# A mixture-of-experts layer: tiles of 128 rows with the weights moving, the hidden rows turned, and row loads ahead of the weights in three buffers

### What does this kernel compute?

```python
def _L0_ffn_ref(hidden_states, Wr, br, W1, W2):      # H=256, FFN=1024, 8 experts
    x = hidden_states.reshape(-1, h)                 # 4096 tokens
    route = jax.nn.sigmoid(x @ Wr + br)
    max_prob = jnp.max(route, axis=1, keepdims=True)
    max_ind = jnp.argmax(route, axis=1)
    out = jnp.zeros_like(x)
    for e in range(n_experts):
        mask = (max_ind == e)[:, None].astype(x.dtype)
        y = jax.nn.gelu(x @ W1[e], approximate=False) @ W2[e]
        out = out + mask * y
    out = out * max_prob
    return out.reshape(b, s, h)

x = x + jnp.tanh(g_xattn[0]) * _L0_xattn_ref(_layernorm(x), ctx_1024, ctx_1024, mask, ...)
x = x + jnp.tanh(g_ffn[0]) * _L0_ffn_ref(_layernorm(x), Wr, br, W1, W2)
```

### What was edited?

In tiles of 128 rows the first layer has the normalized rows as its stationary operand and 512 columns of the weights moving, so that the hidden rows come out as rows by features. After the gelu, TensorE turns them in eight transposes into the T banks, from where the high copy and the low subtraction read. TensorE's order in the step of such a tile is new, and the steps of ScalarE and VectorE are reordered there. The rows have three buffers, and the row load of tile k+1 stands ahead of the weight loads in the queue. Tiles of 256 rows keep their products.

```diff
+NG = 3
...
+        self.singles = sum(tile_halves(i) == 1 for i in range(k))
...
-        g_sb = [sb(f"g{i}", [P, 2, ROW], f32) for i in range(2)]
+        g_sb = [sb(f"g{i}", [P, 2, ROW], f32) for i in range(NG)]
...
+        def turned_hidden(u):
+
+            return HB[2 + u][:].rearrange("p (f n) -> p f n", n=HT)
...
@@ -1207,23 +1214,24 @@
                     load_weights(sp, 1, a)
 
                 def load_rows(a):
-                    wait(sp, s["o_ready"], a.v_before)
+                    wait(sp, s["o_ready"], Tile(a.k - NG + 1).v0 if a.k >= NG else 0)
                     r = sp.value_load(tab[0:1, 0, a.k:a.k + 1], min_val=0, max_val=BINS - a.w)
-                    sp.dma_start(g_sb[a.h][:, 0:a.n], bins[bass.ds(r, a.w), :].rearrange("(n p) c -> p n c", p=P))\
-                      .then_inc(g_in[a.h], 16)
+                    sp.dma_start(g_sb[a.k % NG][:, 0:a.n], bins[bass.ds(r, a.w), :].rearrange("(n p) c -> p n c", p=P))\
+                      .then_inc(g_in[a.k % NG], 16)
 
                 tiles = [Tile(k) for k in range(NT)]
                 load_rows(tiles[0])
                 load_w2(tiles[0])
                 load_w1(tiles[1])
                 load_w1(tiles[2])
+                load_rows(tiles[1])
                 load_w2(tiles[1])
-                load_rows(tiles[1])
+                load_rows(tiles[2])
                 for k in range(2, NT):
                     if k + 1 < NT:
+                        load_rows(tiles[k + 1])
                         load_w1(tiles[k + 1])
                     load_w2(tiles[k])
-                    load_rows(tiles[k])
 
             @blk.gpsimd
             def _(pool):
@@ -1268,8 +1276,13 @@
                     act.activation(h_f[u][:], HB[u][:], ACT.Gelu).then_inc(s["gelu_done"], 1)
                     if u == 0:
                         wait(act, s["y_done"], a.v_before)
-                    act.wait_ge(s["gelu_done"], a.u0 + u + 1)
-                    act.copy(unit_of(h_h, a, u), h_f[u][:].rearrange("p (f n) -> p f n", n=a.w)).then_inc(s["h_hi"], 1)
+                    if a.n == 2:
+                        act.wait_ge(s["gelu_done"], a.u0 + u + 1)
+                        act.copy(unit_of(h_h, a, u), h_f[u][:].rearrange("p (f n) -> p f n", n=a.w)).then_inc(s["h_hi"], 1)
+
+                def hidden_high(a, u):
+                    act.wait_ge(s["hT_done"], 2 * a.singles + u + 1)
+                    act.copy(unit_of(h_h, a, u), turned_hidden(u)).then_inc(s["h_hi"], 1)
 
                 def step(w, a, b):
                     if a is None and w is not None:
@@ -1278,9 +1291,15 @@
                     if a is not None:
                         rows_high(a)
                         w2_high(a)
+                    if a is not None and a.n == 1:
+                        for u in range(a.nu):
+                            hidden(a, u)
                     if w is not None:
                         w1_high(w)
-                    if a is not None:
+                    if a is not None and a.n == 1:
+                        for u in range(a.nu):
+                            hidden_high(a, u)
+                    if a is not None and a.n == 2:
                         for u in range(a.nu):
                             hidden(a, u)
 
@@ -1300,17 +1319,18 @@
                        .then_inc(s["w2_ready"], 1)
 
                 def normalize(a):
-                    dve.wait_ge(g_in[a.h], 16 * (a.m + 1))
+                    dve.wait_ge(g_in[a.k % NG], 16 * (a.k // NG + 1))
                     wait(dve, s["xeT_done"], a.k)
-                    g = g_sb[a.h]
+                    g = g_sb[a.k % NG]
                     for t in range(a.n):
                         dve.tensor_scalar(xe[:, t, :], g[:, t, 0:H], g[:, t, C_MEAN:C_MEAN + 1],
                                           g[:, t, C_RSTD:C_RSTD + 1], ALU.subtract, ALU.mult).then_inc(s["xe_ready"], 1)
 
                 def hidden_low(a, u):
                     dve.wait_ge(s["h_hi"], a.u0 + u + 1)
-                    dve.tensor_tensor(unit_of(h_l, a, u), h_f[u][:].rearrange("p (f n) -> p f n", n=a.w),
-                                      unit_of(h_h, a, u).bitcast(f32), ALU.subtract).then_inc(s["h_ready"], 1)
+                    z = turned_hidden(u) if a.n == 1 else h_f[u][:].rearrange("p (f n) -> p f n", n=a.w)
+                    dve.tensor_tensor(unit_of(h_l, a, u), z, unit_of(h_h, a, u).bitcast(f32), ALU.subtract)\
+                       .then_inc(s["h_ready"], 1)
 
                 def rows_low(a):
                     dve.wait_ge(s["xeT_hi"], a.k + 1)
@@ -1318,7 +1338,7 @@
                        .then_inc(s["xeT_ready"], 1)
 
                 def output(b, t):
-                    g = g_sb[b.h]
+                    g = g_sb[b.k % NG]
                     if t == 0:
                         wait(dve, osc[b.h], 16 * b.s0)
                         dve.tensor_copy(o_idx[b.h][:, 0:b.n], g[:, 0:b.n, C_ID])
@@ -1331,6 +1351,16 @@
                         rows_low(a)
                     if b is not None:
                         output(b, 0)
+                    if a is not None and a.n == 1:
+                        if w is not None:
+                            normalize(w)
+                        w2_low(a)
+                        hidden_low(a, 0)
+                        hidden_low(a, 1)
+                        output(b, 1)
+                        if w is not None:
+                            w1_low(w)
+                        return
                     if a is not None:
                         w2_low(a)
                     if b is not None and b.n == 2:
@@ -1365,6 +1395,8 @@
                         pe.wait_ge(s["xeT_ready"], a.k + 1)
                         pe.wait_ge(s["w1_ready"], w1_count(a))
                     wait(pe, s["gelu_done"], a.bank_free(u))
+                    if a.k and tile_halves(a.k - 1) == 1 and u >= 2:
+                        pe.wait_ge(s["h_ready"], Tile(a.k - 1).u0 + u - 1)
                     for f in unit(a, u):
                         z = slice(f * P, (f + 1) * P)
                         o = (f - unit(a, u).start) * a.w
@@ -1374,9 +1406,29 @@
                             mm = pe.matmul(HB[u][:, o:o + a.w], l, r, start=(n == 0), stop=(n == len(terms) - 1))
                     mm.then_inc(s["l1_done"], 1)
 
+                def first_layer_rows(a, u):
+
+                    if u == 0:
+                        pe.wait_ge(s["xeT_ready"], a.k + 1)
+                        pe.wait_ge(s["w1_ready"], w1_count(a))
+                    wait(pe, s["gelu_done"], a.bank_free(u))
+                    z = slice(u * F // 2, (u + 1) * F // 2)
+                    terms = [(xx[:, c, 0:HT], w[:, c, z]) for c in range(HC) for w, xx in
+                             ((w1_h[a.h], xeT_h), (w1_l[a.h], xeT_h), (w1_h[a.h], xeT_l))]
+                    for n, (l, r) in enumerate(terms):
+                        mm = pe.matmul(HB[u][:], l, r, start=(n == 0), stop=(n == len(terms) - 1))
+                    mm.then_inc(s["l1_done"], 1)
+
+                def turn_hidden(a, u):
+                    pe.wait_ge(s["gelu_done"], max(a.u0 + u + 1, a.bank_free(2 + u)))
+                    for f in range(FC // 2):
+                        mm = pe.transpose(turned_hidden(u)[:, f, :], h_f[u][:, f * P:(f + 1) * P], identf[:])
+                    mm.then_inc(s["hT_done"], 1)
+
                 def second_layer(b, t, chunks):
+                    if chunks[0] == 0:
+                        wait(pe, s["o_ready"], b.v0 if t or b.k == 0 or tile_halves(b.k - 1) == 1 else b.v0 - 1)
                     if t == 0 and chunks[0] == 0:
-                        wait(pe, s["o_ready"], b.v0)
                         pe.wait_ge(s["w2_ready"], b.k + 1)
                     z = slice(t * P, (t + 1) * P)
                     each = FC // b.nu
@@ -1389,9 +1441,24 @@
                     if chunks[-1] == FC - 1:
                         mm.then_inc(s["y_done"], 1)
 
+                def step_single(a, b):
+                    second_layer(b, 0, range(0, FC - 3))
+                    turn(a)
+                    second_layer(b, 0, range(FC - 3, FC))
+                    for u in range(2):
+                        first_layer_rows(a, u)
+                    second_layer(b, 1, range(0, 4))
+                    turn_hidden(a, 0)
+                    second_layer(b, 1, range(4, 6))
+                    turn_hidden(a, 1)
+                    second_layer(b, 1, range(6, FC))
+
                 def step(w, a, b):
-                    lead = 0 if b is None else FC - 2 if b.n == 2 else 2
-                    if b is not None:
+                    if a is not None and a.n == 1:
+                        step_single(a, b)
+                        return
+                    lead = 0 if b is None or b.n == 1 else FC - 2
+                    if lead:
                         second_layer(b, 0, range(0, lead))
                     if a is not None:
                         turn(a)
```

(7 more changed lines are left out.)

### Where does the old version spend its time?

The page is one execution under the profiler, slowest core; times in us unless marked ns, Lnnn a source line. Parts: engine busy times, 40 slices in busy tenths (PEclk is TensorE's granted clock), DMA queues, the critical chain, the costliest instruction groups (busy, mean ns, idle before and its releaser), DMA issues.

```text
span 529.0 us, 9208 instructions
## 1 busy us (share of the span) xinstructions
PE 458.1 (87%) x3314; PEld 366.0 (69%) x3314; DVE 391.1 (74%) x704; ACT 306.6 (58%) x471; POOL 183.5 (35%) x193
## 2 busy tenths in 40 slices
PE   4798998989898988850299999999999999999993
PEld 3344554454545453530289999999999999999993
DVE  3857979797968787777277787778877787787761
ACT  3446655555545523310387776877768777686760
POOL 6592161646371634226002422123221242212311
PEclk9979999999999989895589999999999999999997
DMA  6354121213020202012796657867677666776400
GB/s 179 127 193 123 31 71 50 90 52 101 1 90 1 81 1 81 20 61 81 264 317 207 228 184 247 269 226 230 195 245 273 213 220 197 253 268 201 132 21 21
DMA packets 56333, 77.30 MB, mean 146 GB/s; under 512 B 9162, under 2 KB 47179, under 8 KB 56288
## 3 DMA queue, kind: packets, MB, share of 16 engines
q1 hardware_dynamic: 52272, 65.51, 38.8%
q0 software_dynamic: 4016, 11.20, 5.9%
HBM read 65.50 MB, written 11.77 MB: 146 GB/s over the span
## 4 chain that ended last, share of the span: by engine, by line
PE 44%; DMA 2%; DVE 2%; ACT 2%; issue 1%; SPq 1%; POOL 0%; POOLq 0%
PE O L1387 20%; PE S L1374 15%; PE T L1374 8%; DMA g<-bins 2%; DVE h_l L1312 1%; PE X L1360 1%; ACT h_h L1272 1%; ACT h_f L1268 1%; DVE w_l L1294 0%; POOL out L1237 0%; DVE xe L1307 0%; SPq L285 0%; SPq L1211 0%; SPq L284 0%; DVE o L1326 0%
## 5 line engine op out<-in xcount | busy, mean ns | idle before, releaser
L1237 POOL DMA_INDIRECT out<-o,o_idx x39 | 64.6, 1657 | 209.7 <-DVE o L1326 168.8
L1387 PE MATMUL O<-w_h,h_h 128*128 128x256 f32 x312 | 91.8, 294 | 1.9 <-DVE h_l L1312 1.3
L1387 PE MATMUL O<-w_h,h_l 128*128 128x256 f32 x312 | 88.2, 283 | 0.0
L1387 PE MATMUL O<-w_l,h_h 128*128 128x256 f32 x312 | 88.2, 283 | 0.0
L1374 PE MATMUL S<-xeT_h,w_h 128*128 128x256 f32 (+1 forms) x240 | 67.8, 283 | 2.1 <-DVE xeT_l L1317 2.1
L1374 PE MATMUL S<-xeT_l,w_h 128*128 128x256 f32 (+1 forms) x240 | 68.1, 284 | 0.0
L1374 PE MATMUL S<-xeT_h,w_l 128*128 128x256 f32 (+1 forms) x240 | 68.0, 283 | 0.0
L1312 DVE TENSOR_TENSOR h_l<-h_f,h_h 128x512 fp32r<-128x512 f32 x78 | 51.9, 688 | 21.0 <-ACT h_h L1272 21.0
L1299 DVE TENSOR_TENSOR w_l<-w_raw,w_h 128x2048 fp32r<-128x2048 f32 x23 | 52.7, 2289 | 15.1 <-ACT w_h L1259 15.1
L1387 PEld LDWEIGHTS O<-w_h,h_h 128*128 128x128 f32 x312 | 59.4, 190 | 4.5 <-DVE h_l L1312 2.9
L729 DVE TENSOR_REDUCE smax<-S 128x8 f32<-128x512 f32 x64 | 41.6, 684 | 27.7 <-PE S L1000 27.7
(11 more groups left out here) (202 smaller groups left out, 1050.0 us busy)
## 6 DMA issues: line engine op xcount, KB each, us to landing
w_raw<-W SPq DMA_DIRECT2D x46, 1024.0 KB, 6.7
g<-bins SPq DMA_DIRECT2D x16, 260.0 KB, 2.8
xt<-x SPq DMA_DIRECT2D x8, 512.0 KB, 3.7
pay<-x SPq DMA_DIRECT2D x8, 512.0 KB, 3.7
bins<-padding POOLq DMA_DIRECT2D x2, 1170.0 KB
mi<-mask SPq DMA_DIRECT2D x8, 128.0 KB, 3.7
miT<-maskT SPq DMA_DIRECT2D x8, 128.0 KB, 3.4
g<-bins SPq DMA_DIRECT2D x7, 130.0 KB, 2.0
```

Source lines behind the costliest of these rows:

```text
L1237: pool.indirect_dma_start(out=out_rows, out_offset=bass.IndirectOffsetOnAxis(ap=o_idx[b.h][:, t:t + 1], axis=0), in_=o_sb[b.h][:, t, :], i ...
L1387: mm = pe.matmul(O[t][:, 0:H], hh[b.h][:, f, z], ww[b.h][:, f, :], start=(f == 0 and n == 0), stop=(f == FC - 1 and n == 2))
```

### How long did it take before?

| | |
|---|---|
| time, median of 3 runs | 531.13 us (529.61 to 533.84) |
| time of the profiled execution | 530.78 us, span 529.0 us |
| TensorE matmul busy | 458.1 us (87%) |
| VectorE busy | 391.1 us (74%) |
| ScalarE busy | 306.6 us (58%) |
| GpSimd busy | 183.5 us (35%) |
| mean granted TensorE clock | 0.946 of full speed |
| DMA | 77.30 MB, mean 146 GB/s |

### What was expected?

TensorE was taken to bound the kernel, in seven triples of about 33 us. Late weights (8 and 2.5 us a triple) less 2.5 gained, times 7, less 3 at the start, added about 53 us: 583 us, range 552 to 600.

### What happened to the run time?

Slower: a run takes 19.7% more time than it did.

The changed kernel takes 636.86 us (median of 4 runs, 634.2 to 639.17) for 532.24 us before, measured beside it: a ratio of 1.197, 95% interval 1.1928 to 1.2012. The profiled execution has a span of 637.4 us for 529.0.

A forecast was written before the change was run, and what follows sets the result against it.

The forecast's parts named there:

- the landing of the weights: After wake and three issues in the load queue: a weight load lands 6.7 us later, before casts and subtractions.
- the weights come a step too late: Load queue: its output wait now precedes weights of tiles k+1 and k; second-layer weights come a whole step later.
- ScalarE's cast of them holds the gelus: ScalarE: takes the late second-layer weights ahead of every gelu of their tile; no separate size given.
- 8 us of idle TensorE for each triple: After the next tile's first layer: TensorE done at about 21.5 us, could go on only at 29.5.
- the wait in the small tile's own step: Small tile: its own second-layer weights land some 3 us late, which costs 2 to 3 us.
- the net forecast: Per triple: 8 us idle plus 2.5 for the small tile's late weights, less 2.5 gained; seven triples.
- the later output in the small tile's step: Small tile's step: output moved behind both hidden subtractions, to about 12.5 us into a step of some 10 us.
- the turned path saves 2.5 us a triple: Small tile, loads in time: 1.4 us less for first layer and turns, about 1 us less of TensorE's gap.
- The other 1 us: Gap behind the small tile's first layer: TensorE stands 2.05 us for hidden rows, of which about 1 should go.
- the start gains 3 us: Kernel start: rows of tile 1, waited for over 8.21 us, pass one load of 1 MB, about 3 us.
- The strongest way to faster: Weights land early enough that ScalarE and VectorE absorb the lag: 7 x 2.5 + 3 gained, 510 us; faster by over 1% 0.09.

### Why the prediction had the mechanism right and the size wrong

The main cause of the loss is the wait at the head of the load queue. The row load of tile k+1 needs a buffer of three, and so the output of tile k-2; that output falls in the step just before the one that needs the weights issued behind it. Before, the same wait stood one round later in the queue, and the weights behind it had a whole step more. With a fourth row buffer and nothing else altered the kernel fell from 636.9 to 521.2 us, and with the queue's part of the change alone in the old kernel it rose from 532.1 to 617.9 us.

The prediction was 583 us, with a range of 552 to 600; the time was 636.9. Two sizes failed: the landing of the weights, put too short, and TensorE's low clock behind each wait, put at nothing. Its points:

- That the weights come a step too late, that ScalarE's cast of them holds the gelus, and that TensorE then stands: right. It forecast 8 us of idle TensorE for each triple (two tiles of 256 rows and one of 128) ahead of the second layer of the tile behind the small one; 9.8 us were measured in the triple looked at. For the wait in the small tile's own step it forecast 2 to 3 us, and 2.5 were measured. But the whole triple grew by 14.5 us (32.9 to 47.4), where the net forecast was 8.
- The landing of a load was put at 6.7 us: this step failed. 6.7 is the median over all weight loads, and they come in pairs of which the second lands late. Two neighbouring loads of the kernel before, 1.15 us apart on the queue (KB each, us to landing):

```profile
w_raw<-W SPq DMA_DIRECT2D x1, 1024.0 KB, 5.0
...
w_raw<-W SPq DMA_DIRECT2D x1, 1024.0 KB, 7.5
```

  In the changed kernel the chain goes through the second of a pair each time, 8.61 and 8.38 us in this triple. At two places of the chain that is 1.9 + 1.7 = 3.6 us more than was put down. The trace of before had it.
- TensorE's clock was left out: this step failed too. After 9.8 us idle the granted clock was 0.50 for 5.1 us; 18 products took 4.18 us for 2.16 at full clock and 4 turns 0.87 for 0.44, together 2.4 us on the chain in this triple. The Trainium skill, "TensorE: Matmul & The Clock Gate", section "HAM oscillation — how this bites in real kernels", describes a loop that waits for a load in every round and starts each round at the low clock; the trace agrees, with this 0.50 behind the wait. These two terms, the landing and the clock, make 6.0 of the 6.5 us by which the growth of this triple's chain, 14.5, exceeds the forecast 8. The clock weighs more when one looks at TensorE alone. A triple before, one of the changed kernel in three stretches, 47.2 us together, and one with four row buffers (the stretch, its length, then TensorE's busy time; the granted clock is third from the end):

```profile
316.90:349.80 32.90, 32.75 (x277) 32.45 (x276) 25.68 (x33) 24.41 (x29) 8.57 (x6) 1.00 0.71 233
```

```profile
431.40:447.20 15.80, 13.26 (x87) 12.51 (x86) 8.63 (x13) 7.31 (x10) 1.20 (x1) 0.89 0.38 132
447.20:463.85 16.65, 6.88 (x58) 6.65 (x56) 6.59 (x8) 7.03 (x9) 3.03 (x3) 0.85 0.89 298
463.85:478.60 14.75, 14.75 (x103) 14.75 (x104) 9.93 (x14) 9.13 (x13) 3.29 (x2) 0.82 0.17 33
```

```profile
341.20:372.80 31.60, 31.03 (x248) 30.24 (x248) 25.63 (x33) 24.58 (x30) 8.79 (x5) 1.00 0.73 246
```

  The changed kernel's TensorE was idle for 12.3 us, where 10 to 11 were forecast, and busy for 34.9 us. With four row buffers the same products took it 31.03 us at clock 1.00, so the low clock cost it 3.9 us, of which 2.4 stand on the chain.
- That the later output in the small tile's step adds to the delay: the runs agree with it. With the queue's part alone, where the output still stands ahead of the hidden subtractions, a triple took 45.45 us; with the whole change 47.4 us, although the new path is the shorter one for TensorE. That the output's place is what makes the difference was not tried by itself. Where the loads are late the new path costs 19 us (617.9 to 636.9, the first a single run). With the loads in time, the new path, the new order and four row buffers together gained 11 us (532.1 to 521.2); no run has the new order and four buffers without the new path.
- That the turned path saves 2.5 us a triple: 1.4 of it, for the first layer and the turns, was about right. The first layer took 2.92 us for 2.9 forecast, against 5.33 before, and with four buffers a triple gained 1.3 us (32.9 to 31.6). The other 1 us was to come out of 2.05 us in which TensorE was said to stand behind the small tile's first layer. That was a misreading: the chain leaves TensorE there, but TensorE works on. The same gap one triple later, in the kernel before:

```profile
361.10:363.10 2.00, 1.94 (x17) 1.73 (x15) 1.17 (x3) 1.92 (x4) 0.38 (x1) 1.00 1.02 266
```

  It was busy for 1.94 of 2.00 us, and idle for 0.15 us in the whole triple, so there was no wait to gain. With four buffers its busy time fell by 1.7 us a triple (32.75 to 31.03), and 0.6 us of idling replaced the 0.15. There TensorE waits for the turned rows' subtraction, which VectorE does behind the hidden subtractions, the output and 2.20 us of weights, and those hidden subtractions themselves stand behind a 1.89 us cast on ScalarE.
- That the start gains 3 us, because the rows of tile 1 pass a load of 1 MB: wrong. The rows did come in time, but from the first product of tile 0 to the end of the turn of tile 1's rows TensorE needed 12.5 us before (274.40 - 261.94) and 13.9 us in the changed kernel (278.43 - 264.55). There the first-layer weights of tile 1, which ScalarE casts ahead of the gelus of tile 0, landed 8.60 us after their issue, and the 18 products behind that wait ran in 3.74 us. With four buffers the stretch was 11.5 us (274.51 - 263.04), a gain of 1.0.
- The strongest way to faster, loads in time, was told as 510 us. It is not what happened, but the run with four buffers is that case, and it took 521.2 us: 11 us of the 22 forecast.

One thing was not foreseen: with the order of the queue simply put back and three row buffers the kernel took 557.25 us. The small tile's new step normalizes the next rows early, and these then stood behind two weight loads and landed 7.90 us after their issue; VectorE idled 5.04 us for them. So in this kernel the rows belong ahead of the weights, provided that their wait ends early enough, which takes the fourth buffer. The Trainium skill, "DMA: Bandwidth & Descriptors", section "Rules for kernel authors", says to issue a transfer early and wait for it late. The trace agrees where the buffer is free in time: the rows in front took 521.2 us with four buffers and 636.9 with three.

What is open: how much of the 116 us between three and four buffers is the clock alone was not tried by a run. The 2.4 us a triple on the chain, an estimate of 17 us in all, are read from one triple of the trace; in some others the turns ran at full clock again. And the triples before and after the one looked at, on average 0.5 us longer, the start and the last tiles were not taken apart.

### What carries over to other kernels?

When a load is moved forward in a queue, write down for every load behind it which event now releases it, and how many steps lie between that event and the use: the queue waits in order, and a small load with a tight buffer holds the large ones behind it. One more buffer for the small load (2 KB of each partition here) was worth 116 us. And take a duration from the row of the very instruction that stands on the chain, not from its group's median, above all for loads issued in pairs. Before a stretch in which the chain leaves an engine is counted as idle, look at the busy time of that engine in it.

### What did the runs show of the hardware?

- Of two loads of 1 MB issued 1.15 us apart on one queue, the first landed after 5.0 us and the second after 7.5 in the kernel before, and after 5.8 and 8.6 in one of the changed kernel's pairs. The median of the group, 6.7 us before, lies between the two and belongs to neither.
- After 9.8 us of idle, TensorE's granted clock was at 0.50 for 5.1 us and then back at 0.99. Over 10.1 us around the small tile's first layer, with a wait of 2.5 us, it averaged 0.87. In the run with four row buffers it was 1.00 through a whole triple.
- At full clock, and with a weight load for each, a product with 512 moving columns came every 0.23 us, one with 256 every 0.12 (24 in 2.88), and one with 128 every 0.11 (48 in 5.33): below 256 columns there was next to nothing to gain from moving fewer. This is what makes the turned first layer cheaper, 2.92 us for 12 products against 5.33 for 48.
